# Grouping the score products of each attention step, rescheduling the first norm chain and the first loads of a fused transformer layer

### What is the reference?

```python
n = layernorm(x)
q = (n @ wq).reshape(2, 2048, 2, 4, 128)
k = einsum('bkhl,ld->bkhd', (n @ wk_down).reshape(2, 2048, 2, 32), wk_up)
v = einsum('bkhl,ld->bkhd', (n @ wv_down).reshape(2, 2048, 2, 32), wv_up)
scores = where(causal, einsum('bqhrd,bkhd->bhrqk', q, k) * 128 ** -0.5, lowest)
y = einsum('bhrqk,bkhd->bqhrd', softmax(scores), v).reshape(2, 2048, 1024)
x = x + layernorm(y @ wo)
n = layernorm(x)
h = silu(n @ w1.T * s1) * (n @ w2.T * s2)
h = gelu(h @ h1.T * sh1)
h = gelu(h @ h2.T * sh2)
out = x + layernorm(h @ w3.T * s3)
```

### What was edited?

It has three parts. In `prepare` the hardware loops over the groups are unrolled, the work for groups behind the eighth is dropped, and SyncE issues the first loads of the attention behind the stores of the sixth group and no longer behind those of the fourth. In `attend` TensorE forms both score chunks of a step first and then the transposed pair; where the pair takes two banks, its two masks come behind both products. The table `NEXT` has the pieces of the first norm chain at other steps, and VectorE's work on the flag `cut` stands ahead of the attention's moments.

```diff
-                for e in range(BATCH):
-                    with sp.Fori(e * QG // 2, (e + 1) * QG // 2) as i:
-                        for u in range(2):
-                            ...
-                    if e == 0:
+                for j in range(GROUPS):
+                    u = j % 2
+                    tok = slice(j * GT, (j + 1) * GT)
+                    sp.wait_ge(lo_ready, 3 * (j + 2))
+                    ...
+                    if j == QG + 1:
                         for u in range(2):
                             sp.wait_ge(stored[u], STORES * 16 * (QG // 2 + 1))
-                        sp.wait_ge(lo_ready, 3 * (QG + 1))
                         load_qk(sp, A, q_dram, k_dram, 0, 0)
                         load_v(sp, A, v_dram, 0, 0)
...
-                with dve.Fori(0, GROUPS // 2) as i:
+                for i in range(GROUPS // 2):
                     for u in range(2):
                         j = 2 * i + u
-                        moments(j + 2, u)
+                        if j + 2 < GROUPS:
+                            moments(j + 2, u)
...
-    27: ("y_turn", "y_out"), 29: ("project", "attention_moments", "attention_rstd", "attention_normalise"),
-    30: ("add_attention",), 32: ("x1_moments", "x1_rstd", "x1_normalise"), 33: ("cut",), 36: ("n_turn", "n_out", "n_low"), 38: ("y_turn_1", "y_out_1"),
+    27: ("y_turn", "y_out"), 28: ("project", "cut", "attention_moments"), 31: ("attention_rstd", "attention_normalise"),
+    33: ("add_attention", "x1_moments"), 35: ("x1_rstd", "x1_normalise"), 37: ("n_turn", "n_out", "n_low"),
+    39: ("y_turn_1", "y_out_1"),
...
+                    first = units_before(number)
+                    apart = len(UNITS[k % STEPS]) > 1
+                    def mask(bank, at):
+                        return pe.matmul(bank[:, at:at + P], W["identb"][:, :], mask_k[:, :], start=False, stop=True)
                     for u, unit in enumerate(UNITS[k % STEPS]):
...
-                            if diagonal:
-                                last = pe.matmul(bank[:, at - base:at - base + P], W["identb"][:, :], mask_k[:, :],
-                                                 start=False, stop=True)
-                        last.then_inc(st_ready, 1)
+                            if diagonal and not apart:
+                                last = mask(bank, at - base)
+                        if not (diagonal and apart):
+                            last.then_inc(st_ready, 1)
+                    if diagonal and apart:
+                        for u in range(len(UNITS[k % STEPS])):
+                            mask(s_t[(first + u) % ST_BANKS], 0).then_inc(st_ready, 1)
...
-                        if chunks:
-                            scores_q(chunks[0], h)
+                        for n in chunks:
+                            scores_q(n, h)
                         if p < STEPS and (k := pair_at(p + LAG, last)) is not None:
                             scores_k(k, h * STEPS + k, h)
-                        for n in chunks[1:]:
-                            scores_q(n, h)
```

More of the change, by code:

```diff
@@ L372, in _ @@
                     sp.dma_start(W[n][:, :], s).then_inc(ffn_loaded, 16)
-                for e in range(BATCH):
-                    with sp.Fori(e * QG // 2, (e + 1) * QG // 2) as i:
-                        for u in range(2):
[L376 to L385, removed]
-                    if e == 0:
+                for j in range(GROUPS):
+                    u = j % 2
+                    tok = slice(j * GT, (j + 1) * GT)
+                    sp.wait_ge(lo_ready, 3 * (j + 2))
+                    for c in range(KV):
+                        sp.dma_start(q_dram[0, c * P:(c + 1) * P, tok], qh[u][:, c, :].bitcast(F32))\
+                          .then_inc(stored[u], 16)
+                    sp.dma_start(k_dram[0, :, tok], kh[u][:, :].bitcast(F32)).then_inc(stored[u], 16)
+                    sp.dma_start(k_dram[1, :, tok], kl[u][:, :].bitcast(F32)).then_inc(stored[u], 16)
+                    sp.wait_ge(v_ready, j + 1)
+                    sp.dma_start(v_dram[:, :, j * TPG:(j + 1) * TPG, :], vp[u][:, :, :, :]).then_inc(stored[u], 16)
+                    if j == QG + 1:
                         for u in range(2):
                             sp.wait_ge(stored[u], STORES * 16 * (QG // 2 + 1))
-                        sp.wait_ge(lo_ready, 3 * (QG + 1))
                         load_qk(sp, A, q_dram, k_dram, 0, 0)
@@ L428, in _ @@
                 rstd_of(1, 1)
-                with pool.Fori(0, GROUPS // 2) as i:
+                for i in range(GROUPS // 2):
                     for u in range(2):
                         j = 2 * i + u
-                        rstd_of(j + 2, u)
+                        if j + 2 < GROUPS:
+                            rstd_of(j + 2, u)
                         pool.wait_ge(vf_ready, 1 + j + 1)
@@ L454, in _ @@
                 xnT_out(0, 0)
-                with act.Fori(0, GROUPS // 2) as i:
+                for i in range(GROUPS // 2):
                     for u in range(2):
@@ L460, in _ @@
                         act.activation(kh[u][:, :], psK[0:KV * LAT, :], ACT.Copy).then_inc(hi_ready, 1)
-                        xnT_out(j + 1, 1 - u)
+                        if j + 1 < GROUPS:
+                            xnT_out(j + 1, 1 - u)
                         for c in range(KV):
@@ L531, in _ @@
                                               ALU.subtract).then_inc(lo_ready, 1)
-                            if c == 0:
+                            if c == 0 and j + 2 < GROUPS:
                                 dve.wait_ge(t_ready, j + 1)
@@ L558, in _ @@
                 turn(0, 0)
-                with pe.Fori(0, GROUPS // 2) as i:
+                for i in range(GROUPS // 2):
                     for u in range(2):
@@ L566, in _ @@
                           .then_inc(proj_ready, 1)
-                        turn(j + 1, 1 - u)
+                        if j + 1 < GROUPS:
+                            turn(j + 1, 1 - u)
                         for c in range(KV):
@@ L937, in body @@
                             weigh_sum(job, h)
+                        if last and p == NEXT["cut"]:
+                            dve.wait_ge(cut_noted, HEADS)
+                            dve.tensor_scalar(W["w_cut"][:, :], W["w_cut"][:, :], 0.0, None, ALU.not_equal)\
+                               .then_inc(cut_noted, 1)
+                            dve.wait_ge(cut_noted, HEADS + 1)
+                            dve.reduce_max(F.cut[:, :], W["w_cut"][:, :], AX.X).then_inc(F.cut_found, 1)
+                            dve.wait_ge(F.cut_counted, 1)
+                            dve.tensor_copy(F.cut_count[0:1, 0:1], s_max[2][0:1, 0:1]).then_inc(F.cut_known, 1)
                         if last and p == NEXT["attention_moments"]:
@@ L947, in body @@
                             F.n_low(dve, 0, s_max[1])
[L948 to L956, removed]
                         if p == STEPS // 2:
@@ L994, in scores_k @@
                         pe.wait_ge(mrow_ready, (h + k // STEPS) * JOBS + pair.job + 1)
+                    first = units_before(number)
+                    apart = len(UNITS[k % STEPS]) > 1
+                    def mask(bank, at):
+                        return pe.matmul(bank[:, at:at + P], W["identb"][:, :], mask_k[:, :], start=False, stop=True)
                     for u, unit in enumerate(UNITS[k % STEPS]):
-                        n = units_before(number) + u
-                        bank, base = s_t[n % ST_BANKS], unit[0][2]
-                        pe.wait_ge(exp_done, n + 1)
+                        bank, base = s_t[(first + u) % ST_BANKS], unit[0][2]
+                        pe.wait_ge(exp_done, first + u + 1)
                         for kt, q0, at, diagonal in unit:
```

### What did one profiled run look like?

How to read it: one execution, slowest core, us unless ns; L and a number is a source line. 1 busy time by engine, 2 the same in 40 slices (tenths; PEclk the granted TensorE clock), 3 DMA queues, 4 the chain that set the end, 5 groups by cost and what they waited for, 6 DMA issues and landing times. The chain is left out here.

```text
span 889.1 us, 13763 instructions
## 1 busy us (share of the span) xinstructions
PE 835.7 (94%) x4474; PEld 601.2 (68%) x4474; DVE 642.3 (72%) x1728; ACT 553.9 (62%) x1005; POOL 654.1 (74%) x504
## 2 busy tenths in 40 slices
PE   5857999999999999999999999999978999999995
PEld 4434767677677677676767767767656788787764
DVE  7957677777777777777777777777754778777765
ACT  2531666666666666666665666666545777777874
POOL 3630989899898898999989989889962344443332
PEclk9975999999999999999999999999998999999998
DMA  5578230420303303133042130331001010100000
GB/s 149 178 223 279 78 90 1 107 66 24 91 22 85 90 18 90 32 75 90 1 106 58 33 91 17 90 80 59 1 1 48 24 36 12 36 25 13 13 13 25
DMA packets 25204, 57.11 MB, mean 64 GB/s; under 512 B 4656, under 2 KB 13872, under 8 KB 21808
## 3 DMA queue, kind: packets, MB, share of 16 engines
q1 hardware_dynamic: 25136, 56.25, 23.4%
HBM read 37.32 MB, written 14.20 MB: 58 GB/s over the span
## 5 line engine op out<-in xcount | busy, mean ns | idle before, releaser
L743 POOL TENSOR_TENSOR rest<-prob 128x896 f16<-128x896 f32 (+2 forms) x315 | 504.8, 1633 | 60.7 <-ACT prob L844 60.7
L844 ACT ACTIVATE prob<-s_t 128x512 f32<-128x512 f32 (+1 forms) x576 | 303.3, 575 | 184.3 <-PE s_t L1001 99.8
L891 DVE TENSOR_REDUCE mpart<-s_max 128x1 f32<-128x512 f32 x384 | 261.2, 690 | 105.9 <-PE s_max L987 102.3
L987 PE MATMUL s_max<-ks,qs 96*128 96x512 f32 (+3 forms) x640 | 281.9, 449 | 5.0 <-DVEq L879 4.9
L1042 PE MATMUL acc<-prob,vs 128*99 128x512 bf16 (+3 forms) x640 | 225.1, 357 | 5.3 <-DVE rest L743 3.1
L1044 PE MATMUL acc<-rest,vs 128*99 128x512 f16 (+3 forms) x640 | 215.1, 347 | 0.0
L1001 PE MATMUL s_t<-qs,ks 128*128 128x512 f32 (+3 forms) x640 | 202.0, 389 | 0.0
L887 DVE CUSTOM_DVE_ANT_0 s_max<-s_max,mask_q 128x128 f32<-128x128 f32 (+3 forms) x256 | 125.9, 497 | 32.2 <-PE s_max L987 30.9
L987 PEld LDWEIGHTS s_max<-ks,qs 96*128 96x128 f32 x640 | 124.6, 196 | 29.3 <-issue 5.0
L1001 PEld LDWEIGHTS s_t<-qs,ks 128*128 128x128 f32 x640 | 121.6, 195 | 10.0 <-ACT prob L844 0.4
L1042 PEld LDWEIGHTS acc<-prob,vs 128*99 128x99 bf16 x640 | 80.3, 126 | 46.5 <-issue 12.1
(11 more groups left out here) (147 smaller groups left out, 960.5 us busy)
## 6 DMA issues: line engine op xcount, KB each, us to landing
ks<-k_parts SPq DMA_DIRECT2D x48, 256.0 KB, 6.3
qs<-q_parts SPq DMA_DIRECT2D x46, 256.0 KB, 4.1
vs<-v_parts SPq DMA_DIRECT2D x16, 396.0 KB, 5.0
q_parts<-qh SPq DMA_DIRECT2D x16, 256.0 KB, 2.2
q_parts<-ql SPq DMA_DIRECT2D x2, 2048.0 KB, 14.7
ql<-y_lat SPq DMA_DIRECT2D x8, 512.0 KB, 3.0
ffn_w_raw<-in_ffn_w SPq DMA_DIRECT2D x8, 352.0 KB, 3.0
out<-f_res SPq DMA_DIRECT2D x7, 256.0 KB, 2.3
```

The source lines that it names most:

```text
L743: eng.tensor_tensor(rest[n][:, 0:width], prob[n][:, 0:width], prob[n][:, :].bitcast(BF16)[:, 1::2][:, 0:width], ALU.subtract).then_inc(don ...
L844: act.activation(prob[k % NP_BUF][:, at:at + width], s_t[n % ST_BANKS][:, 0:width], ACT.Exp, scale=ESCALE).then_inc(exp_done, 1)
L891: dve.reduce_max(found, scores, AX.X).then_inc(max_done, 1)
L987: pe.matmul(bank[:, 0:width], qs[e][0:SROWS, q:q + P], ks[e][0:SROWS, c * GT:c * GT + width], start=True, stop=True).then_inc(smax_ready, 1)
```

### What were the times without the change?

| what | value |
|---|---|
| median of 3 runs | 893.94 us (893.29 to 894.26) |
| the profiled execution | 891.19 us, span 889.1 us |
| mean granted TensorE clock | 0.971 of full speed |
| TensorE busy | 835.7 us (94%) |
| GpSimd busy | 654.1 us (74%) |
| VectorE busy | 642.3 us (72%) |
| ScalarE busy | 553.9 us (62%) |

### What did the forecast say?

TensorE, busy 94% of the span, sets the end, so its waits and its order of products count. Gains of 8 + 8 + 5 = 21 us give 873 us, between 863 and 882; faster 0.95.

### Did it help?

Run time went down by 2.3%.

The changed kernel takes 873.17 us (median of 4, 871.12 to 875.54) against 894.1 us of the kernel before, a ratio of 0.9766 (95% interval 0.9738 to 0.9793): 2.3% faster, where 873 us was forecast.

A forecast was written before the change was run, and what follows sets the result against it.

The forecast's parts named there:

- 8 us in the preparation: Preparation: issuing the first loads two groups later removes TensorE's 7.4 us wait; the stage ends 8 us earlier.
- 8 us in the last head: Last head, norm chain: new places give each link one or two steps more; 6 us of waits plus 2 us for the clock.
- 5 us in the masked steps: Attention steps with masks: reordered chunks and masks save 7 to 11 us over some 120 pairs, half taken off: 5 us.
- SyncE is then the limit: Preparation: with the loads' issue before the last two groups' stores, SyncE itself becomes the limit, ending 8 us earlier.
- The gross figure of 7 to 11 us: Masked steps: 0.06 us per chunk moved behind the other, about as much per split pair's second product, over some 120 pairs.
- The loss that was feared: Masked steps: narrow chunks now hide the next weight load badly, so half of 7 to 11 us is taken off.
- both waits of TensorE, 3.1 and 2.9 us: Last head: 3.1 us for a rest on VectorE behind the norm, 2.9 us for the flag; 6 us counted as gain.
- The 2 us that the forecast gave to the clock: Last head: the clock falls behind TensorE's waits; 2 us gained on top of the 6 us.
- The way to a slower end: Attention: late exponentials put GpSimd behind, TensorE waits some 0.1 us in 320 steps: 32 us lost, 905 us; slower 0.03.

### Why was the prediction right, and which of its terms were not?

**The sum was right, two of its three terms were not.** The forecast was 21 us: 8 us in the preparation, 8 us in the last head, 5 us in the masked steps. The medians differ by 20.9 us, the spans of the profiled executions by 18.3 us: 6.3 us in the preparation, 4.8 us in the last head, 8.3 us in the attention, less 1.0 us in the feed-forward stage. The mechanisms held in all three places, but that the sum came out to a tenth is luck: two terms were too large, one too small, and the errors nearly cancel. The main cause is spread over three places that all lie on TensorE's path, each shown by a kernel that changes it alone. Moving the first loads behind the sixth group's stores, alone, saved 7.9 us (0.87%). The new order of products in a step saved 8.3 us of the attention in the profiled execution, made up of the chunks (0.34% alone) and the masks (0.42% alone). The new places of the norm chain, alone, saved 0.54%.

**The preparation, forecast 8 us: the mechanism held.** The loads stood ahead of the fifth group's stores in SyncE's queue, and ScalarE had to wait for those stores before it could overwrite their buffers. ScalarE's timeline has that wait, for the seventh group's keys. Before:

```profile
57.04 0.59 ACT L460 ACTIVATE kh<-psK 64x512 fp32r<-64x512 f32 x1 [10.10 <-DMA v_parts<-vp]
```

With the loads alone moved:

```profile
49.58 0.59 ACT L460 ACTIVATE kh<-psK 64x512 fp32r<-64x512 f32 x1 [1.83 <-DMA v_parts<-vp]
```

Of the 7.46 us between them, 4.15 us is the later issue of the fifth group's last store (51.08 against 46.93 us); the other 3.31 us passed between that issue and ScalarE's start (5.96 against 2.65 us). With the loads alone moved, the hardware loops kept, the first score chunk started at 63.66 us in place of 71.41 us, 7.75 us earlier. In the whole change it started at 65.14 us. SyncE is then the limit, as the prediction had it: its issues stand one right behind the other from the first load, at 54.36 us, to the end of the last store's issue, at 64.15 us, and the first chunk follows 1.0 us behind that end, as it does before (70.41 and 71.41 us). So TensorE stands longer ahead of the first chunk than before, 7.1 us against 4.9 us, and that took back part of the forecast 8 us. Its wait before:

```profile
PE s_max L987 <- DVEq L879: 4.9, 1, 4.9
```

Most of the 1.5 us between 63.66 and 65.14 us shows as a stretch of low clock in that execution, between 39.5 and 43 us, where TensorE was granted 0.54 of full speed, close to the lower of its two levels (1.2 of 2.4 GHz); with the loads alone it was granted 1.00 there. A wait of 1.76 us for VectorE stood ahead of it; with the loops alone unrolled a wait of the same length was followed by 1.00, so the low clock is no fixed cost of the unrolling. The unrolled loops are no clear gain: alone they saved 0.3% (0.1 to 0.5%), and the profile of that run shows the first chunk no earlier.

**The masked steps, forecast 5 us: too small, because half of the gross gain was taken off without a row for it.** The gross figure of 7 to 11 us was right. The chunks alone shortened the attention by 5.3 us, the masks alone by 4.7 us, both together by 8.3 us. The loss that was feared, narrow chunks ahead of the transposed pair that don't hide its weight load, is at most 0.1 us in each head: of the eight jobs of a head (a job is the steps of one group of 512 queries) one grew, from 3.6 to 3.7 us, both with the chunks alone and in the whole change. The mechanism that fits all these rows is the weight load behind a short stream. These groups of the page before are weight loads of the transposed pair, in fp32, and of the mask, in bf16 (busy us, mean ns of one, idle time ahead):

```profile
L1001 PEld LDWEIGHTS s_t<-qs,ks 128*128 128x128 f32 x640 | 121.6, 195 | 10.0 <-ACT prob L844 0.4
...
L1005 PEld LDWEIGHTS s_t<-mask_k,identb 128*128 128x128 bf16 x256 | 24.8, 97 | 32.1 <-issue 24.3
```

An fp32 load takes 195 ns. Products of 512 columns follow one another at 0.22 us, so they cover it; a mask of 128 columns, a quarter of that, does not. The old order put an fp32 load behind a mask twice in a step with a split pair (one that takes two banks); the new one never does there, since the masks stand side by side and ahead of the 99-column bf16 loads, which take 126 ns. One split step went from 1.34 to 1.20 us. With the chunks alone it took 1.30 us and with the masks alone 1.26 us, so in such a step the two savings nearly add up.

The step from 16-bit to fp32 products by itself is not the cost. In the same step of the kernel before, a score chunk stands behind a value product of 512 columns in f16 and ends 0.22 us behind it (303.05 and 302.83 us), where the chunk behind the mask ends 0.29 us behind it:

```profile
302.45 0.38 PE L1044 MATMUL acc<-rest,vs 128*99 128x512 f16 x1
302.47 0.58 PE L987 MATMUL s_max<-ks,qs 96*128 96x512 f32 x1
```

That the whole stretch saves 1.7 us less than the two parts one by one comes from elsewhere: more than half of it from one job of each head, 15.16 us long before, in which the masks alone save 0.14 us, the chunks alone 0.04 us and both 0.04 us. Why they don't add up there was not traced. The Trainium skill, in "TensorE: Matmul & The Clock Gate", section "LDWEIGHTS (loading the stationary operand)", gives the load's time by its number of columns, without a term for the type; worked out from its figure, my estimate is about 107 ns for 128 columns. The trace differs: 195 ns in fp32 and 97 ns in bf16 for the same 128 columns, and the measurement decides; by that estimate the old order would have cost less than it did.

The gain is the same in every head. The transposes of the row maxima of the same job in two consecutive heads start at 307.20 and 379.60 us before, 72.40 us apart, and at 297.17 and 368.51 us after, 71.34 us apart (71.73 us with the chunks alone, 71.81 us with the masks alone).

**The last head, forecast 8 us: too large, because the chain still ties VectorE to GpSimd.** The forecast took away both waits of TensorE, 3.1 and 2.9 us, and put no new ones in their place. After the change TensorE waits 1.85, 1.33 and 0.34 us for rests and 1.19 us for a normalised tile, 4.7 us in all, so most of the 6 us came back as smaller waits. The timeline after shows how, for VectorE and for TensorE: VectorE stands 3.42 us until GpSimd, behind a rest of its own, has the norm's factor, and only after the normalisation does it take the rest that TensorE needs:

```profile
643.89 1.37 DVE L259 TENSOR_SCALAR ql<-s_max,fr_mv_a,fr_rstd_a 128x128 f32<-128x128 f32 x4 [3.42 <-POOL fr_rstd_a L227]
```

```profile
646.78 0.43 PE L1052 MATMUL acc<-prob,vs 128*99 128x512 bf16 x1 [1.85 <-DVE rest L745]
```

The 2 us that the forecast gave to the clock are not shown as a gain of their own. Before, TensorE ran at the lower of its two levels in two stretches of the last head, each behind one of the two waits (windows of the kernel before; the columns are the length, the busy time and instructions of TensorE, its weight loads, VectorE, ScalarE and GpSimd, the granted clock, and the transfers):

```profile
659.20:662.60 3.40, 3.40 (x11) 2.23 (x12) 2.19 (x11) 0.31 (x1) 3.40 (x2) 0.50 0.00 0
...
666.00:669.40 3.40, 2.93 (x9) 1.73 (x9) 1.66 (x5) 1.09 (x2) 0.76 (x1) 0.51 0.00 0
```

After, the clock stays up through the smaller waits:

```profile
645.00:652.00 7.00, 3.89 (x21) 2.38 (x22) 5.11 (x15) 2.34 (x5) 6.92 (x7) 1.00 0.00 0
```

By subtraction this would leave 2.6 us for the clock and the shorter masked steps: 6.0 us of waits went, and 0.9 us of a wait for ScalarE at the end of the last head, and 4.7 us came. But the norm chain alone, moved in the kernel before, brought this stretch to 27.14 us, the whole change to 27.15 us, and with the chain alone the clock did fall: behind a first wait of 1.86 us TensorE ran at 0.50 of full speed, was granted 0.94 over the stretch in place of 1.00, and waited 3.3 us in place of 4.7 us. So between these two kernels neither the clock nor the new order of products makes a difference. Where TensorE runs faster it waits longer, and the chain on VectorE and GpSimd sets the pace: from the start of its first normalisation to that of its second it takes 8.68 us with the chain alone and 8.67 us in the whole change. The 4.8 us lie in two places: TensorE comes to the transposes of the second normalisation 20.8 us behind the stretch's start in place of 24.2 us, and from there to the first product of the feed-forward stage it takes 6.4 us in place of 7.7 us. How much of that is the clock against the kernel before stays open.

**The way to a slower end did not come.** It was that later exponentials would let GpSimd fall behind and TensorE wait 0.1 us in each step. Between 95 and 630 us of the changed kernel TensorE waits for GpSimd's rest once, 0.6 us.

**What stays open.** The feed-forward stage, which the change leaves alone, took 209.3 us before and 210.3 us after, and between 208.9 and 212.3 us in the profiles of the kernels that change one part; why was not pursued. The medians differ by 2.4 us more than the profiled executions, because that of the kernel before lies 2.9 us below its median; in which stage the rest lies, no trace shows. In both kernels the first 15.6 us of attention, behind TensorE's wait for SyncE, run at the lower level of the clock (0.50); the change does not touch that.

### What carries over to other kernels?

Order matmuls so that no slow weight load follows a short stream: put the short ones side by side, ahead of the cheapest load. In a transfer queue, what is needed last is issued last; loads put ahead of stores whose buffers are waited for held back the release of those buffers by 7.5 us here, more than half of it by the later issue. When a wait is moved by moving its work to later steps, follow the whole chain through every engine that runs it in order: what the first engine gains may come back as smaller waits at each link. A faster engine then gains nothing: here the last head took 27.1 us with TensorE's clock at 0.94 and at 1.00.

### What did the runs show of the hardware?

VectorE's normalisation of a group, four instructions, takes 1.11 us alone, about 1.5 us where one tensor operation of GpSimd on 128x256 elements falls wholly into it, and 2.0 to 2.1 us where two do. The groups of the unrolled loops in which TensorE waits longest for it (1.37 to 1.76 us, against 0.57 to 0.71 us in the kernel before, ahead of its wait of 7.4 us) are those of 2.0 to 2.1 us: there the two engines meet at another phase. Timeline of VectorE before, with one such operation of GpSimd inside (37.30 to 38.09 us):

```profile
36.73 1.45 DVE L501 TENSOR_SCALAR y_lat<-x_all,mv,rstd 128x128 f32 x4
```

After, VectorE with none inside, and another group with two:

```profile
37.60 2.00 DVE L500 TENSOR_SCALAR y_lat<-x_all,mv,rstd 128x128 f32<-128x128 f32 x4
...
43.71 1.11 DVE L500 TENSOR_SCALAR y_lat<-x_all,mv,rstd 128x128 f32<-128x128 f32 x4
```

GpSimd's two operations inside the slow group:

```profile
38.06 0.65 POOL L436 TENSOR_TENSOR vf<-vf,vp 128x256 f32<-128x256 f32 x1 [1.51 <-ACT vp L468]
38.80 0.72 POOL L437 TENSOR_TENSOR vp<-vf,zeros 128x256 bf16<-128x256 f32 x1
```

The Trainium skill says, in "SBUF — State Buffer", section "Who interferes with whom", that VectorE's tensor_scalar can run in a mode in which it and GpSimd contend for one pair of ports and the later one waits; the trace agrees, with 1.11 us against 2.00 us, though no run shows which mode the instruction ran in.
